# Patch embedding of a fusion layer: pixels loaded as shifted copies of image rows, in the layout the embedding contracts over

## The diff under test

The pixels are loaded so that the contracted index lies on the partitions from the start. The index (channel, row in patch i, column in patch j) is cut in two parts: channels 0 and 1 with runs of 4 columns j (128 partitions, 4 contractions), and channel 2 with runs of 2 (128 partitions, 2 contractions). A slab of 16 partitions holds, for each i, the 14 image rows 16 g + i, starting at the column 4 k or 2 k; so each image is read eight times over, by 16 DMAs of 224 pieces of 848 or 840 bytes, and column j of patch q is then found at stride 16 on the free axis. ScalarE takes the high part and GpSimd the low part straight from these buffers, in two instructions an image each (784 and 392 elements a partition). The reordering copies, the transposes and their PSUM exits are gone; the weight of the embedding is loaded in the matching order by 16 DMAs, and the embedding still has 18 matmuls of 392 columns for each output half. The preparation of the first two images is ordered anew: SyncE issues the loads of images 1 and 2 ahead of some weights.

```diff
-    px_rows = PAIR * channels * grid
-    px_cols = patch * side
-    HALF = patch * patch // 2
-    FILL = ((0, 5), (5, 10), (10, grid))
-    FILLS = 2 * len(FILL)
     HIDS = 4
-    MOVES = 4
-
-    x_rows = x.rearrange("b c (g i) w -> (b c g) (i w)", i=patch)
+
+
+    RUNS = (4, 2)
+    SLABS = tuple([(k, c) for k in range(patch // 4) for c in range(2)] if part == 0 else
+                  [(k, 2) for k in range(patch // 2)] for part in range(2))
+    SLAB_DMAS = 16 * len(SLABS[0])
+    TAPS = sum(RUNS)
+
+    x_img = x.rearrange("b c (g i) w -> (b c) i g w", i=patch)
+    w_runs = [w_embed.rearrange("(c i k a) d -> c k i a d", c=channels, i=patch, a=run) for run in RUNS]
     out_rows = out.rearrange("b s d -> (b s) d")
     txt_rows = txt.rearrange("b s d -> (b s) d")
 
...
-        raw = sb("raw_pixels", [px_rows, px_cols])
-        pix = sb("patch_pixels", [px_rows, grid, patch * patch])
-        patT = split("patches_T", [P, 2, PAIR * channels * patches])
-        we = split("w_embed", [P, 2 * channels, dim])
+        raw = [sb(f"raw_pixels{i}", [P, grid, side]) for i in range(2)]
+        patT = split("patches_T", [P, TAPS, PAIR * patches])
+        we = split("w_embed", [P, TAPS, dim])
         wqk = split("w_qk", [P, DC, dim])
...
-        FILL_NEEDS = [(1 if hi <= grid // 2 else 2) + 2 * half for half in range(2) for _, hi in FILL]
+        def raw_taps(part):
+            return raw[part][:, :, :].rearrange("p g (q j) -> p j g q", j=patch)[:, 0:RUNS[part]]
+
+        def pat_taps(t, part, par):
+            first = sum(RUNS[:part])
+            return t[:, first:first + RUNS[part], par * patches:(par + 1) * patches].rearrange(
+                "p a (g q) -> p a g q", q=grid)
 
         def flat(pair_of_parts):
...
         def _(sp):
-            sp.dma_start(raw[:, :], x_rows[0:px_rows, :]).then_inc(px_loaded, 16)
-            sp.dma_start(wstage[1][:, :].rearrange("p (c d) -> p c d", d=dim),
-                         w_embed.rearrange("(c p) d -> p c d", p=P)).then_inc(w_loaded[3], 16)
+            def load_pixels(image, part):
+                for i, (k, c) in enumerate(SLABS[part]):
+                    width = (grid - 1) * patch + RUNS[part]
+                    first = RUNS[part] * k
+                    sp.dma_start(raw[part][i * patch:(i + 1) * patch, :, 0:width],
+                                 x_img[bass.ds(image * channels + c, 1), :, :, first:first + width]
+                                 ).then_inc(px_loaded[part], 16)
+
+            def next_pixels(image):
+                for part in range(2):
+                    sp.wait_ge(pat_lo, 2 * image - 1 + part)
+                    load_pixels(image, part)
+
+            load_pixels(0, 0)
+            for part in range(2):
+                for i, (k, c) in enumerate(SLABS[part]):
+                    first = sum(RUNS[:part])
+                    sp.dma_start(wstage[1][i * patch:(i + 1) * patch, :].rearrange("p (a d) -> p a d", d=dim)
+                                 [:, first:first + RUNS[part], :], w_runs[part][c, k]).then_inc(w_loaded[3], 16)
+                if part == 0:
+                    load_pixels(0, 1)
             for par in range(2):
                 sp.sem_inc(stored[par], STORES)
             sp.dma_start(wstage[0][:, 0:DC * dim].rearrange("p (c d) -> p c d", c=DC),
                          wq.rearrange("(c p) d -> p c d", p=P)).then_inc(w_loaded[0], 16)
             sp.dma_start(wstage[0][:, DC * dim:2 * DC * dim].rearrange("p (c d) -> p c d", c=DC),
                          wk.rearrange("(c p) d -> p c d", p=P)).then_inc(w_loaded[1], 16)
+            next_pixels(1)
             sp.dma_start(wstage[0][:, 2 * DC * dim:3 * DC * dim].rearrange("p (c d) -> p c d", c=DC),
                          wv.rearrange("(c p) d -> p c d", p=P)).then_inc(w_loaded[2], 16)
             sp.dma_start(pos[:, :, :], pos_embed.rearrange("o (t p) d -> p (o t) d", p=half_rows)
...
                          w_gate.rearrange("(c p) d -> p c d", p=P)).then_inc(w_loaded[4], 16)
-            sp.wait_ge(px_moved, MOVES)
-            sp.dma_start(raw[:, :], x_rows[px_rows:2 * px_rows, :]).then_inc(px_loaded, 16)
-
+            next_pixels(2)
...
                 at = Slot(kind, k)
-                if kind in (SECOND, ODD):
-
-                    sp.wait_ge(px_moved, MOVES * (k + 1))
-                    sp.dma_start(raw[:, :], x_rows[bass.ds((k + 1) * px_rows, px_rows), :]
-                                 ).then_inc(px_loaded, 16)
+                if at.refill:
+                    next_pixels(n + 3)
                 par = 0 if kind in (SECOND, ODD, ODD_LAST, END) else 1
                 if at.ahead:
...
+            def patches_lo(image, par, part):
+                pool.wait_ge(pat_hi, 2 * image + part + 1)
+                nc.gpsimd.tensor_tensor(pat_taps(patT[1], part, par), raw_taps(part),
+                                        pat_taps(patT[0], part, par).bitcast(F32), ALU.subtract).then_inc(pat_lo, 1)
+
             inverse_std_and_shift(0)
             for t in range(T):
...
                     hid_lo(m, 0, 1)
                     hid_lo(m, 0, 2)
+                if at.refill:
+                    patches_lo(n + 3, 0, 0)
                 inverse_norm(n)
                 if at.ff:
                     hid_lo(m, 0, 3)
+                if at.refill:
+                    patches_lo(n + 3, 0, 1)
+                if at.ff:
                     hid_lo(m, 0, 4)
                     hid_lo(m, 0, 5)
                 inverse_std(1, n)
@@ -462,7 +493,12 @@
                     normalise_x(n + 1, 1, 2)
                 if at.ff:
                     hid_lo(m, 1, 1)
+                if at.refill:
+                    patches_lo(n + 3, 1, 0)
+                if at.ff:
                     hid_lo(m, 1, 2)
+                if at.refill:
+                    patches_lo(n + 3, 1, 1)
                 if kind == FIRST:
 
...
 
-            def fill(j, pair, use, bank):
-
-                pe.wait_ge(px_moved, MOVES * pair + FILL_NEEDS[j])
-                lo, hi = FILL[j % 3]
-                if above_zero(use - 1):
-                    pe.wait_ge(tp_split, use - 1)
-                for g in range(lo, hi):
-                    src = pix[:, g, (j // 3) * HALF:(j // 3 + 1) * HALF]
-                    done = nc.tensor.transpose(tp[bank][:, (g - lo) * px_rows:(g - lo + 1) * px_rows], src,
-                                               ident[0:px_rows, 0:px_rows])
-                done.then_inc(transposed, 1)
-
-            def embed(f, patches_ready):
-
-                if patches_ready is not None:
-                    pe.wait_ge(tp_split, patches_ready)
-                dst = ab[2][:, 0:PAIR * patches].rearrange("p (b s) -> p b s", b=PAIR)
-                for c in range(channels):
-                    for half in range(2):
-                        done = mm3(dst, [w[:, 2 * c + half, f * P:(f + 1) * P] for w in we],
-                                   [p[:, half, :].rearrange("p (b s) -> p b s", b=PAIR)
-                                    [:, :, c * patches:(c + 1) * patches] for p in patT],
-                                   c == 0 and half == 0, c == channels - 1 and half == 1)
+            def embed(f, images_ready):
+
+                if images_ready is not None:
+                    pe.wait_ge(pat_lo, 2 * images_ready)
+                for a in range(TAPS):
+                    done = mm3(ab[2][:, 0:PAIR * patches], [w[:, a, f * P:(f + 1) * P] for w in we],
+                               [q[:, a, :] for q in patT], a == 0, a == TAPS - 1)
                 done.then_inc(embedded, 1)
 
...
 
                     pe.wait_ge(y_done, 3 * n + 3)
-                    embed(0, at.use("fill5") + 1)
+                    embed(0, n + 4)
                 if at.ahead:
                     project(n + 1, 0, at.use("x1") + 1)
...
-
             def tokens_hi(dst, f, use, bank):
                 hi_part(dst[:, f, 0:tokens], tp[bank][:, 0:tokens], transposed, use + 1, tp_hi)
 
-            def move_pixels(pair, step):
-
-                half, side_ = step // 2, step % 2
-                cols = slice(side_ * grid // 2, (side_ + 1) * grid // 2)
-                act.wait_ge(px_loaded, 16 * pair + 16)
-                nc.scalar.activation(
-                    pix[:, cols, half * HALF:(half + 1) * HALF].rearrange("r g (i j) -> r g i j", j=patch),
-                    raw[:, :].rearrange("r (i g j) -> r g i j", i=patch, j=patch)
-                    [:, cols, half * patch // 2:(half + 1) * patch // 2, :], ACT.Copy).then_inc(px_moved, 1)
+            def patches_hi(image, par, part):
+                hi_part(pat_taps(patT[0], part, par), raw_taps(part), px_loaded[part], SLAB_DMAS * (image + 1), pat_hi)
 
             def embedding_out(f, pair):
...
 
-            for step in range(2):
-                move_pixels(0, step)
-            hi_part(flat(we)[0], wstage[1][:, :], w_loaded[3], 16, we_hi)
-            for step in range(2, MOVES):
-                move_pixels(0, step)
```

(100 more changed lines are left out.)

8 lines of the change are left out of this document (removed).

## What the kernel has to compute

```python
# x (64, 3, 224, 224), txt (64, 77, 256), all float32
def _L0_tok_ref(raw_pixels, W_embed, b_embed, pos_embed):      # patches of 16 x 16, 14 x 14 of them
    patches = raw_pixels.reshape(B, C, NP_SIDE, PATCH, NP_SIDE, PATCH)
    patches = patches.transpose(0, 2, 4, 1, 3, 5).reshape(B, NUM_PATCHES, PATCH_DIM)
    x = jnp.einsum('bnd,de->bne', patches, W_embed) + b_embed   # 768 -> 256
    return x + pos_embed
def _L0_attn_ref(x, Wq, Wk, Wv):
    q = jnp.einsum('bsd,ed->bse', x, Wq)
    k = jnp.einsum('bsd,ed->bse', x, Wk)
    v = jnp.einsum('bsd,ed->bse', x, Wv)
    attn = jax.nn.softmax(jnp.einsum('bqd,bkd->bqk', q, k), axis=-1)
    y = jnp.einsum('bqk,bkd->bqd', attn, v) + x
    return y / jnp.linalg.norm(y, axis=-1, keepdims=True)
def _L0_ffn_ref(x, w_gate, w_up, w_down):                       # integer weights / 127, hidden 768
    h = jax.nn.silu(gate) * up
    return jnp.einsum('bsh,dh->bsd', h, wd)
h = jnp.concatenate([_L0_tok_ref(x, ...), txt], axis=1)         # 196 + 77 = 273 tokens an image
h = h + _L0_attn_ref(_layernorm(h), ...)
h = h + _L0_ffn_ref(_layernorm(h), ...)
```

## Baseline

| what | value |
|---|---|
| time, median of 3 | 1730.27 us (1729.52 to 1730.7) |
| span of the profiled execution | 1730.1 us |
| TensorE (PE) busy | 1644.1 us, 95% of the span |
| VectorE (DVE) busy | 1397.9 us, 81% |
| ScalarE (ACT) busy | 1036.3 us, 60% |
| GpSimd (POOL) busy | 731.8 us, 42% |
| DMA | 66.05 MB, 31628 packets, 14.4% of the 16 engines' span |
| chain that ended last | PE 73%, DVE 18%, issue 6%, ACT 2%, DMA 1% |
| granted TensorE clock, mean | 0.987 |

### One profiled run, no edit

One profiled execution on the slowest core, in us unless ns is written; L12 is line 12 of the kernel. 1 busy time (PEld: TensorE's weight loads), 2 busy tenths in 40 slices (PEclk: granted clock), 3 DMA queues, 4 the chain that ended last, 5 costly groups with the idle time before them and its releaser, 6 DMA issues.

```text
span 1730.1 us, 42090 instructions
## 1 busy us (share of the span) xinstructions
PE 1644.1 (95%) x12912; PEld 1600.7 (93%) x12912; DVE 1397.9 (81%) x3478; ACT 1036.3 (60%) x2957; POOL 731.8 (42%) x1238
## 2 busy tenths in 40 slices
PE   5689999999999999999999999999999999999997
PEld 4589999999999999999999999999999999999986
DVE  3568889888888888888988888888888888888885
ACT  3356666666566665666665666666666666566653
POOL 0225345434444444444543534543444444444452
PEclk9789999999999999999999999999999999999999
DMA  5101111101111101111110111110111110111000
GB/s 157 31 4 46 43 38 44 43 10 44 43 38 44 44 21 32 44 39 42 44 34 18 44 43 38 44 43 11 44 43 38 44 44 21 31 44 41 12 16 21
DMA packets 31628, 66.05 MB, mean 38 GB/s; under 512 B 2892, under 2 KB 28658, under 8 KB 28914
## 3 DMA queue, kind: packets, MB, share of 16 engines
q1 hardware_dynamic: 31602, 65.72, 14.4%
HBM read 47.81 MB, written 17.89 MB: 38 GB/s over the span
## 4 chain that ended last, share of the span: by engine, by line
PE 73%; DVE 18%; issue 6%; ACT 2%; DMA 1%; POOL 0%; DVEq 0%; POOLq 0%; SPq 0%; ACTq 0%
PE feed_forward L620 14%; PE feed_forward L621 13%; PE attention L501 11%; PE attention L502 11%; PE attention L503 11%; DVE h_mid L1186 8%; PE transposing L555 4%; DVE z_norm L1206 3%; PE transposing L672 3%; PE transposing L595 3%; PE transposing L524 3%; PE transposing L547 2%; ACT tanh L951 2%; DVE hid L1229 1%; DVE patches_T_lo L1141 1%
## 5 line engine op out<-in xcount | busy, mean ns | idle before, releaser
L419 POOL TENSOR_TENSOR hid_T_lo<-hid,hid_T_hi 128x273 fp32r<-128x273 f32 x384 | 277.1, 734 | 272.2 <-ACT hid_T_hi L889 272.1
L1229 DVE TENSOR_TENSOR hid<-gated,feed_forward 128x273 f32<-128x273 f32 x384 | 166.2, 433 | 96.3 <-PE feed_forward L621 80.1
L620 PE MATMUL feed_forward<-z_T_hi,w_up_T_hi 128*128 128x274 f32 x768 | 228.6, 315 | 1.3 <-DVE gated L1220 1.3
L620 PE MATMUL feed_forward<-z_T_hi,w_gate_T_hi 128*128 128x274 f32 x768 | 220.4, 305 | 0.0
L389 POOL TENSOR_TENSOR minus_mean<-mean_var,minus_one 98x3 f32<-98x3 f32 x64 | 12.3, 192 | 475.9 <-DVE mean_var L1199 475.9
L621 PE MATMUL feed_forward<-z_T_lo,w_up_T_hi 128*128 128x274 f32 x768 | 210.4, 291 | 0.0
L621 PE MATMUL feed_forward<-z_T_lo,w_gate_T_hi 128*128 128x274 f32 x768 | 210.0, 290 | 0.0
L620 PE MATMUL feed_forward<-hid_T_hi,w_down_T_hi 128*128 128x274 f32 x768 | 203.6, 297 | 2.7 <-POOL hid_T_lo L419 2.7
L889 ACT ACTIVATE hid_T_hi<-hid 128x273 fp32r<-128x273 f32 x384 | 164.5, 428 | 65.3 <-DVE hid L1229 62.3
L621 PE MATMUL feed_forward<-hid_T_lo,w_down_T_hi 128*128 128x274 f32 x768 | 199.5, 290 | 0.0
L951 ACT ACTIVATE tanh<-feed_forward 128x273 f32<-128x273 f32 x384 | 151.8, 395 | 73.3 <-PE feed_forward L621 68.5
(11 more groups left out here) (123 smaller groups left out, 5260.7 us busy)
## 6 DMA issues: line engine op xcount, KB each, us to landing
raw_pixels<-in_x SPq DMA_DIRECT2D x32, 1176.0 KB
out_h<-result SPq DMA_DIRECT2D x64, 196.0 KB
h<-in_txt SPq DMA_DIRECT2D x64, 77.0 KB
out_h<-result SPq DMA_DIRECT2D x64, 77.0 KB
w_stage<-in_L_tok_W_embed SPq DMA_DIRECT2D x1, 768.0 KB, 10.1
result<-in_L_ffn_w_gate SPq DMA_DIRECT2D x1, 768.0 KB, 9.2
result<-in_L_ffn_w_up SPq DMA_DIRECT2D x1, 768.0 KB, 4.8
result<-in_L_ffn_w_down SPq DMA_DIRECT2D x1, 768.0 KB, 4.7
```

Source lines behind the costliest of these rows:

```text
L419: nc.gpsimd.tensor_tensor(hidT[1][:, c, 0:tokens], hid[HID(m_par, c)][:, :], hidT[0][:, c, 0:tokens].bitcast(F32), ALU.subtract).then_inc( ...
L620: nc.tensor.matmul(dst, weights[0], right[0], start=start, stop=False)
L1229: nc.vector.tensor_tensor(hid[HID(m_par, c)][:, :], ga[c % 2][:, :], fb[(2 * c + 1) % 3][:, 0:tokens], ALU.mult).then_inc(hid_done, 1)
```

## Measured

Change in run time: +36.3%.

The kernel with the change takes 2356.64 us (2352.76 to 2370.78) against 1729.89 us, four executions each: 1.3635 times the time before (95% interval 1.3594 to 1.3675). The prediction was 1674 us, between 1642 and 1722.

What follows compares the result with a forecast made beforehand. The prediction took TensorE to bound the steady slots (1644 us busy of 1730, 73% of the chain of waits). It summed 1730 - 76 - 10 + 15 + 15 = 1674 us, between 1642 and 1722.

Steps and rivals of the forecast that it cites:

- the loads of the slots would stay hidden: Image loads in steady slots: 3584 pieces need at most 22 us of a 27 us slot, likely less, so stay hidden.
- The case in which it would end slower: Single-buffered image loads take over 22 us; ScalarE waits 1 to 2 us every slot; about 1760 us; slower 0.12.
- GpSimd's subtractions were charged 15 us: GpSimd subtracts 1176 elements an image, about 200 us in all; 15 us charged for collisions with VectorE and later norms.
- The transposes were to be worth 76 us: TensorE loses 896 transposes, about 0.085 us each; all 76 us lie on the path and are saved.
- the relief of the other engines 10: VectorE loses about 107 us of low parts, ScalarE some 220 us of work; mostly not the limit, counted 10 us.
- ScalarE's new high parts were put at 84 us: ScalarE, relieved of some 220 us of copies and high parts, gets back about 1.3 us an image, 84 us.
- The start was charged 15 us: Before the first embedding, two larger images and the weight must land; 15 us charged for that and weights queued behind.

## Afterwards

### Why the prediction was wrong

The step that failed is that the loads of the slots would stay hidden and cost nothing. The main cause, shown: each of the 16 loads of an image writes into only 16 neighbouring partitions, and so the pixels came at about 130 GB/s. At that rate the 3.02 MB of an image (8 x 185.5 + 8 x 183.8 KB) need 23.3 us. With the rows of each load sent to every eighth partition instead, the same bytes and pieces, and only the order of the loads changed besides, the rate rose to 200 to 225 GB/s and the kernel fell from 2356.6 to 1901.5 us. The sum over the parts is taken in the profiled spans, from the first and last start of `hid`, the product in the feed-forward that every image has six times:

| part | us | from |
|---|---|---|
| destination of the loads, steady slots | +413 | 2165.3 with the change, 1752.2 with spread rows |
| the same, start | +39 | first `hid` at 177.6, with spread rows at 138.5 |
| GpSimd's subtractions, steady slots | +165 | 1754.2 with one of the 14 patch rows loaded, 1589.5 with next to no subtraction besides |
| the rest of the start | +38 | first `hid` at 138.5 with spread rows, at 100.3 before |
| all else in the steady slots, the transposes among it | -31 | 1589.5 against 1620.8 in the kernel before |
| left over between the two baselines | -2 | 1752.2 against 1754.2 |
| sum | +622 | 2351.9 - 1730.1 |

Point by point:

- **The loads were to stay hidden, with at most 22 us of a 27 us slot.** This is the step that failed first. The bound came from a weight of 768 rows of 1 KB that landed in 4.8 us, scaled by the number of pieces to 3584. That weight went to 128 partitions, and the pixels before to 84; neither row tells of a load into 16. The scaled figure came near the truth by chance (23.3 us), but was taken as an upper bound, "likely less". The number of pieces was the wrong measure: with 256 pieces of 12,544 bytes an image in place of 3584, into the same partitions, the kernel took 2373 us. Nor were the bytes as such too many: they are five times those before, and the spread rows move the same bytes.
- **From 23.3 us to a slot of 34.4 us.** Even a load of 23.3 us fits in a slot. What was missed is what waits for it and what it waits for. There is one buffer, whose next load starts only after GpSimd's subtraction; the 77 text rows that VectorE and GpSimd need before that subtraction are issued behind the pixel loads, and took 14 us to land. The transfer is thus in a loop with some 8 us of engine work (from 1057.6, when the text rows have landed, to 1065.8, when the next load is issued) rather than beside it. With the text rows on ScalarE's queue, but issued at nearly the same time, they still took 12.5 us, and the kernel 2211 us, 145 us less. With the spread rows and the old queue order VectorE's waits for text rows fell from 431 us to 11 us. So that wait was one for slow pixel loads. And with 7 of the 14 patch rows loaded, into the same partitions, the kernel took 1925 us: slow loads cost nothing while they are short against the round trip.
- **The case in which it would end slower** had this loop in part (one buffer, loads that start only after the last subtraction and take over 22 us), without the text rows, and gave 1760 us, 1 to 2 us a slot. VectorE alone waited 431 us for text rows and ScalarE 385 us for pixels, over 6 us a slot each. The condition was priced as a small overrun of a slot, not as a round trip.
- **GpSimd's subtractions were charged 15 us for collisions and later norms.** Their busy time was forecast well (200 us; 141 + 75 = 216 measured). The price was off by a factor of eleven: 165 us. The place in GpSimd's in-order queue, which is in the diff, was not laid against what waits behind it. With one of the 14 patch rows loaded, so that transport costs nothing, VectorE waited 108.4 us in 61 waits for `one_over_norm`, which stands behind the subtractions and which the residual `h_mid` needs. TensorE waited, in the slots, 69 us for the low parts of the pixels and 68 us for those of `hid`, which VectorE makes behind `h_mid`. In the kernel before, the three were 10, 0 and 3 us. With next to no subtraction they were 11, 0 and 14 us, and that kernel took 1753.2 us in place of 1924.8. The run cuts the delay in the queue and the collisions together, so their shares are open. The Trainium skill, page SBUF — State Buffer, section SBUF: two separate sides, says that VectorE and GpSimd share one pair of ports as an exclusive lock held for a whole instruction. The trace fits: an `h_mid` beside three GpSimd instructions took 2.32 us, ending 0.27 us after the last of them, and 0.47 alone.
- **The transposes were to be worth 76 us, and the relief of the other engines 10.** The transposes were on the path, but with transport and GpSimd out of the way the steady slots gained 31 us (25.7 to 25.2 us a slot) for both. TensorE was busy 98.2% of the middle of the run before and 96.5% then: part of the freed time became waits for z (17 to 27 us) and for the low parts of `hid` (3 to 14 us). So even without the two costs the gain would have been less than half of the 86 us in the sum. In the relief, ScalarE's new high parts were put at 84 us; they took 2.45 us an image, 157 us. That no run parts from the transposes.
- **The start was charged 15 us.** It was 77 us: the first embedding began at 60.4 us and not at 22.2, since the loads of images 0 and 1 at 130 GB/s come first and two weights wait behind image 2. With spread rows it began at 39.5 us, and 38 us were left.
- A smaller loss on top: TensorE stood idle for about 8 us of every slot (381.6 us busy in the 500 us from 500 to 1000), and its granted clock was 0.886 on average in place of 0.987; the mean of the gate's first matmuls went from 305 to 316 ns.

The page that bears on the main cause is the Trainium skill's SBUF — State Buffer, section Door 1: The DMA port swizzle. It gives 16 DMA ports of 27.2 GB/s, four neighbouring partitions together on one, so partitions 0 to 15 reach four of them: about 109 GB/s, 104 measured there. By its formula every eighth partition reaches eight ports, and for eight it gives about 218 GB/s. The runs here agree in the main (129 to 131 GB/s with 16 neighbouring partitions, 200 to 225 with every eighth). They differ in that 130 is above 109; that loads following each other overlap in different ports is argued and was not tried.

Not tried, and so open: the spread rows together with the subtraction back on VectorE or behind `one_over_norm`, and so whether this layout can beat 1730 us at all. An estimate from the parts, if both costs were removed whole: 138.5 us until the first `hid` (spread rows), 1589.5 us to the last (next to no subtraction) and 9.0 us behind it (before) are 1737 us. In it the low parts cost nothing; on VectorE, which made those of the first two images, they took 1.47 + 0.81 us an image.

### What to carry to other kernels

Price a load by where it lands as well as by its bytes and pieces: take its rate only from a transfer that reaches the same number and spread of partitions, and if a layout has small slabs, let each spread over the partitions (a contraction does not care in which order its rows stand, if the weight has the same order). When a load grows to a good part of a slot, follow the round trip of its buffer and see what other transfers queue behind it, before calling it hidden. Work given to a less busy engine costs what it delays: the instructions behind it in that engine's in-order queue, and those that wait for its own result. What it adds to the busy share says nothing of that.

### What the runs showed of the hardware that was not expected

- Loads into 16 neighbouring partitions moved 120 to 135 GB/s in the slots, whether in pieces of 848 or of 12,544 bytes; loads of the same bytes into every eighth partition 200 to 208 there and 225 at the start. The kernel before moved 219 GB/s (2 to 10 us) and 312 GB/s (10 to 18 us) into 84 and 128 partitions.
- 77 rows of 1 KB took 14.0 us to land behind the pixels in one queue (DMA share 1.07 and 120 GB/s meanwhile) and 12.5 us in a queue of their own (1.17 and 127 GB/s).
- An `h_mid` of VectorE took 2.32 and 2.79 us beside three instructions of GpSimd and 0.47 us alone.
- GpSimd subtracted 784 elements a partition in 2276 ns and 392 in 1212 ns, reading one side at a stride of 64 bytes: 2.9 and 3.1 ns an element, against 2.7 for the 273 adjacent ones before.
